# Products that nobody reads, put into three waits of the matmul engine at the head of layer 1

## The edit

A helper issues whole-bank products of the identity with the cosine table; nothing reads the bank afterwards. It is called with bank 7 and five products ahead of XNT, with bank 3 and five products ahead of CT, behind a wait until DVE has read the gate's columns from that bank, and with bank 3 and three products ahead of V1.

```diff
+            def keep_busy(n, times):
+                for _ in range(times):
+                    mm(bank[n][:, :], ident, cosT[:, :])
+
...
                 pe.wait_ge(s["w_in"], LOADED)
                 pe.wait_ge(s["pool_init"], 5)
+                keep_busy(7, 5)
                 fills(("XNT", 0), b)
                 pe.wait_ge(*read(("XNT", 0), b))
...
                 mm(bank[3][:, 0:3], mean_rep[:, :], wgate[:, :]).then_inc(s["gl_ready"], 1)
-                for key in OPS["pe"]["start"][3:8]:
+                for key in OPS["pe"]["start"][3:7]:
                     fills(key, b)
+                pe.wait_ge(s["gmax_ready"], b + 1)
+                keep_busy(3, 5)
+                fills(("CT", 0), b)
                 pe.wait_ge(*read(("CT", 0), b))
-                for key in OPS["pe"]["start"][8:]:
+                for key in OPS["pe"]["start"][8:12]:
+                    fills(key, b)
+                keep_busy(3, 3)
+                for key in OPS["pe"]["start"][12:]:
                     fills(key, b)
```

## What the kernel has to compute

```
x   = layernorm(x)
nq  = rms(x @ w_cq);  ckv = rms(x @ w_ckv)           # "latents": one product with wcat
q   = concat(nq @ w_dq_nope, rope(nq @ w_dq_rope))
k1  = concat(ckv @ w_dk_nope, rope(x @ w_krope) / N_HEAD);  v1 = ckv @ w_dv
kw  = concat_rope(x @ w_wink);  vw = x @ w_winv
idx = sort(top_k(x @ w_imp, 32))                     # selected tokens
gate = softmax(mean(x @ w_gate))
out = g0 * attn(q, k1, v1) + g1 * attn(q, ks[idx], vs[idx]) + g2 * attn(q, kw, vw)
```

## Baseline

| | |
|---|---|
| time, median of 3 runs | 1319.22 us (1317.01 to 1319.35) |
| profiled execution: its time, its span | 1318.2 us, 1316.5 us |
| mean granted clock of PE | 0.922 |
| PE busy | 1137.7 us (86%) |
| DVE busy | 865.2 us (66%) |
| ACT busy | 602.2 us (46%) |
| chain that ended last, by engine | PE 48%, issue 32%, DVE 14% |

### Profiler output for the unedited kernel

How to read it: one execution, slowest core, us unless ns; L and a number is a source line. 1 busy time by engine, 2 the same in 40 slices (tenths; PEclk the granted TensorE clock), 3 DMA queues, 4 the chain that set the end, 5 groups by cost and what they waited for, 6 DMA issues and landing times.

```text
span 1316.5 us, 29798 instructions
## 1 busy us (share of the span) xinstructions
PE 1137.7 (86%) x10369; PEld 761.7 (58%) x10369; DVE 865.2 (66%) x1970; ACT 602.2 (46%) x1700; POOL 365.0 (28%) x289
## 2 busy tenths in 40 slices
PE   3759999988967999988987699998897689999888
PEld 2426675765633677666554466766564357676655
DVE  6774668765576476786466657777647656687764
ACT  2623655553352455455235256545524426554541
POOL 2343353200034514500003363340003334523000
PEclk9878999999976899899998699989998869998999
DMA  8500000001200000000110000000021000000002
GB/s 134 114 0 9 1 2 2 2 2 39 68 1 8 2 2 2 2 2 1 57 50 1 8 2 2 1 2 1 10 64 35 1 8 2 2 2 1 2 21 60
DMA packets 45307, 24.02 MB, mean 18 GB/s; under 512 B 20704, under 2 KB 43560, under 8 KB 45136
## 3 DMA queue, kind: packets, MB, share of 16 engines
q1 hardware_dynamic: 40880, 20.31, 6.7%
q10 hardware_dynamic: 4272, 1.70, 0.5%
HBM read 20.93 MB, written 1.40 MB: 17 GB/s over the span
## 4 chain that ended last, share of the span: by engine, by line
PE 48%; issue 32%; DVE 14%; POOL 2%; DMA 2%; ACT 1%; DVEq 1%; SPq 0%; POOLq 0%; ACTq 0%
PE bank L1209 38%; PE bank L1256 8%; DVE probT L703 2%; DVE arena L903 2%; DMA bias<-ext_dram 1%; DVE rk L824 1%; PE bank L1317 1%; DVE nmax L771 1%; DVE rk L825 1%; POOL qy L562 1%; POOL og L553 1%; POOL og L555 1%; DVE rs L619 0%; PE bank L1311 0%; DVE rs L618 0%
## 5 line engine op out<-in xcount | busy, mean ns | idle before, releaser
L1091 ACT ACTIVATE prob<-bank,nmax 128x128 f32<-128x128 f32 (+3 forms) x512 | 263.4, 529 | 114.5 <-DVE nmax L771 66.1
L1209 PE MATMUL bank<-arena 32*128 32x384 f32 (+3 forms) x3328 | 272.2, 465 | 24.9 <-DVE arena L903 22.4
L771 DVE TENSOR_REDUCE nmax<-bank 128x1 f32<-128x128 f32 (+2 forms) x384 | 171.9, 505 | 109.8 <-PE bank L1209 107.8
L1209 PEld LDWEIGHTS bank<-arena 32*128 32x128 f32 x3328 | 156.2, 196 | 119.6 <-issue 54.6
L1256 PE MATMUL bank<-cst,prob 128*128 128x128 f32 x1280 | 180.8, 283 | 24.0 <-ACT prob L1091 19.1
L1047 ACT ACTIVATE probT<-bank 128x512 f32<-128x512 f32 x176 | 101.8, 599 | 173.8 <-PE bank L1256 173.8
L1256 PEld LDWEIGHTS bank<-cst,prob 128*128 128x128 f32 x1280 | 146.4, 144 | 55.5 <-ACT prob L1091 40.5
L553 POOL TENSOR_TENSOR og<-og 128x512 f32<-128x512 f32 x16 | 20.2, 1266 | 443.5 <-DVE og L729 267.4
L1209 PE MATMUL bank<-xnT,wexp 128*128 128x512 f32 x256 | 115.6, 594 | 0.5
L1209 PE MATMUL bank<-probT,arena 128*32 128x128 f32 x2560 | 93.3, 290 | 16.6 <-DVE probT L703 16.6
L703 DVE COPY probT<-bank 128x512 f32<-128x512 f32 x144 | 95.8, 684 | 17.7 <-PE bank L1256 17.7
(11 more groups left out here) (267 smaller groups left out, 1745.5 us busy)
## 6 DMA issues: line engine op xcount, KB each, us to landing
wexp<-L_ffn_kernel_gating_EDF SPq DMA_DIRECT2D x32, 128.0 KB, 2.2
wexp<-L_ffn_kernel_up_EDF SPq DMA_DIRECT2D x32, 128.0 KB, 2.2
wexp<-L_ffn_kernel_down_EFD SPq DMA_DIRECT2D x32, 128.0 KB, 2.1
bias<-ext_dram SPq DMA_DIRECT2D x8, 256.0 KB, 10.6
xs<-x_next ACTq DMA_DIRECT2D x4, 256.0 KB, 2.7
out<-x SPq DMA_DIRECT2D x4, 256.0 KB, 3.7
wwink<-L_attn_w_wink SPq DMA_DIRECT2D x3, 256.0 KB, 4.5
wselk<-L_attn_w_selk SPq DMA_DIRECT2D x3, 256.0 KB, 4.6
```

The lines of the kernel that those rows point to most:

```text
L771: ins = dve.tensor_reduce(nmax[:, r, k:k + 1], bank[r][:, c0:c0 + w], AX_X, ALU.max, negate=True)
L1091: ins = act.activation(prob[:, r, c0:c0 + w], bank[r][:, c0:c0 + w], ACT.Exp, bias=nmax[:, r, k:k + 1], accum_out=sums[:, g % 2, a, q, r:r ...
L1209: return pe.matmul(out, l, r, start=start, stop=stop, skip_group_check=True)
```

## Forecast, written ahead of the run

At the head of layer 1 no engine is full; the last handover between matmul engine, VectorE and ScalarE sets the time. 4 x (2.6 + 0.9) = 14 us gained gives 1305 us, between 1297 and 1314 us.

## Timing with the edit

Faster: a run takes 1.2% less time than it did.

| | before | after |
|---|---|---|
| time, median (lowest to highest) | 1318.12 us (1317.00 to 1319.35) | 1302.75 us (1300.69 to 1305.11) |
| ratio, 95% interval | | 0.9884, 0.9863 to 0.9905 |
| profiled execution: its time, its span | 1318.2 us, 1316.5 us | 1305.11 us, 1303.4 us |
| mean granted clock of PE | 0.922 | 0.953 |

What follows compares the result with a forecast made beforehand.

Steps and rivals of the forecast that it cites:

- the clock behind the first wait: Head of layer 1: five products in the 4.98 us wait lift the 0.50 clock behind it, 2.6 us on the path.
- All three terms: Behind the first wait: transposes 0.5 us, 136-wide products 1.0 us, next four instructions 1.1 us, together 2.6 us.
- Faster queries are off the path: Second fill: four query and key products end long before VectorE turns the queries; their gain only lengthens the third wait.
- The fear of overrunning: First two waits: five products overrun by about 1 us each, higher clock lost at next gap, 1323 us; slower had 0.05.
- The 0.9 us beyond: From V1 on: where the clock holds, V1's 2.07 us halves and scores shorten, up to 2 us; 0.9 us on average.

## Looking back

### Why the prediction was right

The prediction said 1305 us, between 1297 and 1314; 1302.75 us was measured, 15.4 us faster. A fill is what the change puts into a wait of PE: products that nobody reads, five in the first wait (for the normalised rows), five in the second (for the latents), three in the third (for the turned queries, ahead of V1, the product for the values). The head is the start of layer 1 in each of the four passes. Gains inside a pass come from one traced execution of each kernel.

**The main cause: the clock behind the first wait.** The prediction read the transposes, the 136-wide wcat product and the first keys as running at half clock after 4.98 us of idle time, put 2.6 us on them, and put those on the path because DVE waits for the product behind them. All three terms came close to their size: the transposes from 1.12 to 0.66 us, the wcat product from 2.18 to 1.19, the keys from 3.09 to 1.88, and DVE's scaling of the rotary key came 2.61 us earlier after the transposes at the start of the head. The whole chain of DVE behind it (latents, ranks, queries) moved by the same amount, so V1, which waits for DVE, started 25.0 instead of 27.6 us into the head in all four passes: 2.65 + 2.59 + 2.66 + 2.52 = 10.4 us. With the first fill alone the kernel took 1307.29 us against 1317.65, 10.4 us faster; with the second and third fill but not the first, 1318.08 us, ratio 1.0003 (0.9993 to 1.0013). So the first fill, through the clock behind the first wait, is the main cause of the outcome. The other two fills do nothing without it; with it, they brought 5.0 us more (15.4 against 10.4 us; the intervals of the two ratios do not touch).

**From V1 to the end: not as forecast.** The prediction let each pass keep its 2.6 us. Of the twelve passes traced with the first fill and at most three products in the third wait, only three did (two with the whole change, one with the first fill alone). In the other nine the clock was low through V1 and the first scores, and at the end of the second scores, the next block of score products, only 0.1 to 0.6 us were left. Eight of these nine still ended 2.9 to 3.7 us ahead, because a stretch of low clock some 157 us after the transposes was about half as long as before and one some 197 us after them did not come. In the first pass of the change the lead over the kernel before grew there from 0.2 to 1.5 us and then to 3.1 us. In the ninth both came as before, and it gained 0.8 us. So the close match of 10.4 us to V1 with the 10.4 us of the first fill alone is in part luck. Without the first fill both stretches stayed as they were in all four passes, so the later gain too came only with the first fill; why the stretches shortened was not tested.

**The clock behind the wait.** The granted clock was 0.50 (1.2 GHz) in the stretch behind the wait before, and 1.00 (2.4 GHz) with five products in it. The Trainium skill, TensorE: Matmul & The Clock Gate, Part 1, says of PE's clock that "the default state is throttled, and activity releases the throttle"; this trace agrees, 0.50 without the products and 1.00 behind them for the same instructions.

**Faster queries are off the path: right.** The prediction said the second fill's gain would only lengthen the third wait. The four query and key products took 3.89 instead of 7.49 us, and the idle time ahead of V1 grew from 2.91 to 3.76 us in spite of three products that run for 2.84 us. In the kernel without the first fill the queries took the same 3.89 us, and the time did not move (1318.08 us).

**The fear of overrunning: not borne out, but close.** The strongest way to the other side was that five products would end later than the wait and make the time 1323 us (which the prediction did not add up: 1 us at each of two waits in four passes would be 8 us on 1319). The five took 4.46 us, where 4.6 us was estimated. The first five left 0.68 us of idle time; the second five ended at the very start of the transposes they precede, which began 0.15 us after DVE's last latents, as before.

**The 0.9 us beyond: right in size by luck, half right in mechanism.** The passes gained 2.97, 3.65, 3.19 and 3.58 us, on average 0.75 us more than the 2.6 us to V1, where 0.9 was forecast from a clock that holds in V1 in some passes and then also shortens the scores. In passes 2 and 4 it did hold in V1 (1.15 instead of 2.07 us), but the scores did not shorten: they took 4.45 and 4.33 us against 4.30 and 4.27 before, because the clock fell inside them. In passes 1 and 3 the clock fell ahead of V1, the scores took 5.50 us, and by the end of the second scores all but 0.2 to 0.3 us of the gain had been lost. Their 3.0 and 3.2 us came from the two later stretches, which were not forecast.

**The third wait was left half open.** Three products end 3.76 us before V1 can start, and the prediction expected the clock to fall there in some passes. It fell in two of four with three products, and in all four without any; with seven, which leave 0.33 us, it held in all four, V1 took 1.15 us, the scores 2.86 us, and the kernel took 1290.33 us against 1317.65 before, some 12 us better than the change as made. By the end of the second scores its four passes were 16.2 us ahead of the kernel before, and at their ends 23.4 us (7.9 and 13.4 us with three products), so most of the difference arises in the head. What is not settled is the worth of the second fill by itself and, to better than some microseconds, that of the third.

### What to carry to other kernels

Look at the granted clock right behind each wait of the matmul engine, and ask of each stretch at the low clock whether the next engine waits for its end: filling a wait with products that nobody reads brought a later product forward by 2.6 us in a pass where that was so, and by nothing where the products behind it only ran into a later wait. Let a fill reach almost to the end of the wait: the same third wait was worth 12 us more with seven products, which left 0.33 us, than with three, which left 3.76 us. What a fill costs that runs past the wait was not measured here. Judge such a change by the end of the pass as well as by the place where it acts: of the twelve traced passes with the first fill and at most three products in the third wait, nine lost most of the 2.6 us within 25 us of V1, and eight of them won as much back 100 us later and more.

### What the runs showed of the hardware

The low clock did not come at the same places with the same work. With the change, passes 1 and 3 and passes 2 and 4 ran the same program, with the same 3.76 us of idle time ahead of V1, and V1 took 2.07 us in the former and 1.15 us in the latter. At a wait near 228 us the clock was 0.50 for a 2 us stretch in the kernel before and averaged 0.82 over it after the change, and near 268 us it was 0.50 and 1.00, at the same place in the program and behind waits as long as before (2.02 and 2.03 us at the first, 3.36 us both times at the second). The Trainium skill, TensorE: Matmul & The Clock Gate, Part 1, says that the point at which the clock rises shifts from run to run. Here it also shifted from pass to pass of one run: with the change the clock rose again some 34 us into the head in pass 1 and some 30 us into it in pass 2, and its fall shifted too, from ahead of V1 to the scores behind it. So what a clock gain in front of an idle gap brings to the end cannot be read from one pass: the third pass with the first fill alone and the third pass without the third fill were 0.5 and 0.6 us ahead at the end of the second scores, and ended 3.7 and 0.8 us ahead.
